# Feed-forward of a decoder layer: where the turn of the gated rows, the down product and its addition stand among the next batches' work

## The chip, the cores and the metric

The kernel runs on one core of a Trainium2 chip. A core has five engines with queues of their own: PE (TensorE, matrix products; its weight loads are listed as PEld), DVE (VectorE), ACT (ScalarE), POOL (GpSimd) and SP (SyncE, which here only starts transfers). Each engine takes its instructions strictly in the order in which they are written; engines wait for one another through semaphores. The metric is the time of one execution on the device in microseconds (us), as the median of several runs.

## What is computed

One decoder layer on 16 batches of 128 rows of 512 numbers: causal self-attention with 16 heads, banded cross-attention with 8 heads, and a feed-forward with quantised operands; each adds its result to x.

```python
x = x + attention(layernorm(x))
x = x + cross_attention(layernorm(x), ctx)
x = x + ffn(layernorm(x))

def bit_linear(x, w, g):          # of the feed-forward
    xn = rms_norm(x, g)
    s = 127 / clip(max(abs(xn)), 1e-5)          # by row
    return (clip(round(xn * s), -128, 127) / s) @ weight_quant(w).T
y = bit_linear(x, gate_w, g1)     # 512 -> 2 x 1408
gate, up = split(y, 2)
h = gate * sigmoid(gate) * up
out = bit_linear(h, down_w, g2)   # 1408 -> 512
```

The quantised rows and the ternary weights are whole numbers, so the products run in bf16, and the scales are multiplied in behind them.

## The kernel before

The core runs the self-attention, then the cross-attention, then the feed-forward. The change lies in the feed-forward alone. There the unit of work is one batch: 128 rows, one to a partition. The order of the work is written out by hand: each engine has a function `ffn_step(b)` with its instructions, and calls it for b = 0, 1, ... 17 (PE writes out the first batches one by one and enters `ffn_step` at b = 2). One call holds work of several batches: `real(b - 2)` and the like leave out what doesn't exist at either end. Names below are those of the profile.

What is done for one batch b, and by which engine:

- DVE makes x_xg (the normalised rows times a weight, `rows_weighted`, L1762), their row maxima x_amax and the scale (`rows_scale`); ACT scales and rounds them (x_xr, L1358); DVE clips them to whole numbers in bf16 (x_xq, L1785). PE turns them (`rows_turned`, L1194, 4 transposes into T) and ACT copies the turned rows to SBUF (x_xqT, L1369).
- The gate product is cut into three chunks c = 0, 1, 2 of 512, 512 and 384 columns (`gate_up(b, c)`, L1176). A chunk fills one half of a pair of PSUM buffers (Sm or Se, in turn) with 8 matmuls. ACT takes the silu of it (x_silu, L1344), DVE multiplies it with the other half (`hidden(b, c)`: x_h, L1796); these are called h(b,c) below. A chunk's buffers are free when the h of two chunks earlier is there.
- ACT sums the squares of each chunk of x_h (x_sq, L1352); POOL multiplies each chunk with the second norm's weight (x_hg, L1485); DVE takes its maximum (x_hparts, L1803), the whole maximum x_hmax, the mean square x_hms; POOL takes the root (x_rms, L1500); DVE makes the scale x_hscale (L1832).
- ACT scales and rounds the 1408 columns (x_hr, L1365, `hidden_rounded`), DVE clips them to bf16 (x_hq, L1839, `hidden_quantised`).
- PE turns x_hq (`hidden_turned`, L1186, 11 transposes into T), ACT copies the turned rows to SBUF (x_hqT, L1374).
- PE makes the down product (`down`, L1203, 11 matmuls into Bb), DVE adds it to the rows of x (`added`, X, L1844), and SP writes them out.

In `ffn_step(b)` the chunks of batch b stand beside the scales, the rounding and the quantising of batch b-1, the first steps of batches b+1 to b+3, and the last steps of an older batch. In the kernel before, PE turns x_hq of batch b-1 at the end of the call, makes the down product of b-2 behind chunk 0 of b, and DVE adds it ahead of the quantising of b-1.

Of the kernel before, what the change touches and what calls it, by code (L numbers as in the profile page):

```python
# [10 lines left out]
ACT = mybir.ActivationFunctionType  # L11
# [15 lines left out]
F = 1408  # L27
# [850 lines left out]
def real(b):  # L878

    return not isinstance(b, int) or 0 <= b < B  # L880


def cross_and_ffn(nc, t, dram, out, first, ctx):

    def sb(name, shape, dt, own=ctx):
        return own.enter_context(nc.sbuf_tensor(f"x_{name}", shape, dt))

    def sem(name):
        return ctx.enter_context(nc.semaphore(f"x_{name}"))
# [27 lines left out]
    with ExitStack() as later:  # L917
# [3 lines left out]
        hq, hqT = sb("hq", [P, F], BF16, later), sb("hqT", [P, F], BF16, later)  # L921
# [63 lines left out]
    hq_ready, t2_full, hqT_ready = sem("hq_ready"), sem("t2_full"), sem("hqT_ready")  # L985
# [14 lines left out]
    def wait(eng, signal, count):  # L1000

        if count > 0:
            eng.wait_ge(signal, count)

    @block.tensor
    def _(pe):
# [155 lines left out]
        def gate_up(b, c):  # L1162

            lo, hi = CHUNKS[c]
            n = NC * b + c
            wait(pe, xqT_ready, b + 1)
            wait(pe, h_ready, n - 1)
            if n == 0:
                wait(pe, w_clipped, len(PIECES))
                wait(pe, mx_ready, SLOTS * B)  # L1170
            if n == 1:
                wait(pe, ex_ready, SLOTS * B)
            for bank, at in ((Gb[n % 2], 0), (Ub[n % 2], F)):
                for k in range(KD):
                    w = k * 2 * F + at
                    mm = pe.matmul(bank[:, 0:hi - lo], xqT[b % 2][:, k * P:(k + 1) * P], gateQ[:, w + lo:w + hi],  # L1176
                                   start=(k == 0), stop=(k == KD - 1))
            mm.then_inc(gu_full, 1)

        def hidden_turned(b):  # L1180
            wait(pe, hq_ready, b + 1)
            wait(pe, hqT_ready, b)
            if b == 0:
                wait(pe, o_ready, B)
            for k in range(KF):
                mm = pe.transpose(T2[:, k * P:(k + 1) * P], hq[:, k * P:(k + 1) * P], t["ident_b"][:, :])  # L1186
            mm.then_inc(t2_full, 1)

        def rows_turned(b):
            wait(pe, xq_ready, b + 1)  # L1190
            wait(pe, xqT_ready, b)
            wait(pe, x_new, min(B, B - 2 + b))
            for k in range(KD):
                mm = pe.transpose(T1[:, k * P:(k + 1) * P], xq[:, k * P:(k + 1) * P], t["ident_b"][:, :])  # L1194
            mm.then_inc(t1_full, 1)

        def down(b):
            wait(pe, hqT_ready, b + 1)
            wait(pe, x_done, b)
            if b == 0:  # L1200
                wait(pe, gate_ready, B)
            for k in range(KF):
                mm = pe.matmul(Yb[:, :], hqT[:, k * P:(k + 1) * P], downQ[:, k * D:(k + 1) * D],  # L1203
                               start=(k == 0), stop=(k == KF - 1))
            mm.then_inc(y_full, 1)

        def ffn_step(b):
            if real(b):
                gate_up(b, 0)
            if real(b - 2):  # L1210
                down(b - 2)
            if real(b):
                gate_up(b, 1)
            if real(b + 1):
                rows_turned(b + 1)
            if real(b):
                gate_up(b, 2)
            if real(b - 1):
                hidden_turned(b - 1)

        first["tensor"](pe, beside)
        for s in range(5, SLOTS):
# [15 lines left out]
        last_product(B - 1)  # L1238
        gate_up(1, 2)
        rows_turned(2)  # L1240
        hidden_turned(0)
        for b in range(2, B + 2):
            ffn_step(b)

# [1 line left out]
    def _(act):  # L1246
# [88 lines left out]
        def silu_chunk(b, c):  # L1335
            lo, hi = CHUNKS[c]
            n = NC * b + c
            wait(act, gu_full, n + 1)
            wait(act, f1_ready, b + 1)
            if n == 0:  # L1340
                wait(act, w_whole, len(PIECES))
                wait(act, se_full, SLOTS * B)
            wait(act, h_ready, n - 1)
            act.activation(silu[n % 2][:, 0:hi - lo], Gb[n % 2][:, 0:hi - lo], ACT.Silu,  # L1344
                           scale=f1[:, b % 4:b % 4 + 1]).then_inc(silu_ready, 1)

        def squares(b, c):
            lo, hi = CHUNKS[c]
            wait(act, h_ready, NC * b + c + 1)
            wait(act, hms_ready, b)  # L1350
            wait(act, ss_ready, NC * b + c)
            act.activation(sq[:, 0:hi - lo], h[:, lo:hi], ACT.Square, scale=F ** -0.5 / 127.0,  # L1352
                           accum_out=ss[:, c:c + 1]).then_inc(ss_ready, 1)
# [6 lines left out]
        def hidden_rounded(b):  # L1360
            wait(act, hscale_ready, b + 1)
            wait(act, hq_ready, b)
            if b == 0:
                wait(act, se_full, SLOTS * B)
            act.activation(hr[:, :], hg[b % 2][:, :], ACT.Copy, bias=MAGIC, scale=hscale[:, 0:1]).then_inc(hr_ready, 1)  # L1365
# [3 lines left out]
            act.activation(xqT[b % 2][:, :], T1[:, 0:D], ACT.Copy).then_inc(xqT_ready, 1)  # L1369

        def ffn_step(b):
            if real(b - 2):
                wait(act, t2_full, b - 1)
                act.activation(hqT[:, :], T2[:, 0:F], ACT.Copy).then_inc(hqT_ready, 1)  # L1374
            if real(b - 1):
                squares(b - 1, 2)
            if real(b):
                silu_chunk(b, 0)
                squares(b, 0)
            if real(b - 1):  # L1380
                hidden_rounded(b - 1)
            if real(b + 2):
                rows_rounded(b + 2)
            if real(b):
                silu_chunk(b, 1)
            if real(b + 1):
                rows_copied(b + 1)
            if real(b):
                silu_chunk(b, 2)
                squares(b, 1)  # L1390
# [241 lines left out]
    def _(dve):  # L1632
# [55 lines left out]
        def statistics(b):  # L1688
            wait(dve, x_new, b + 1)
            dve.bn_stats(t["stats"][:, b, :], t["X"][:, b, :]).then_inc(n_stats, 1)  # L1690
# [96 lines left out]
        def hidden(b, c):  # L1787
            lo, hi = CHUNKS[c]
            n = NC * b + c
            wait(dve, silu_ready, n + 1)  # L1790
            if n == 0:
                wait(dve, w_whole, len(PIECES))
                wait(dve, se_full, SLOTS * B)
            wait(dve, ss_ready, NC * (b - 1) + c + 1)
            wait(dve, hg_ready, NC * (b - 1) + c + 1)
            dve.scalar_tensor_tensor(out=h[:, lo:hi], in0=Ub[n % 2][:, 0:hi - lo], scalar=f1[:, b % 4:b % 4 + 1],  # L1796
                                     in1=silu[n % 2][:, 0:hi - lo], op0=ALU.mult, op1=ALU.mult).then_inc(h_ready, 1)

        def hidden_maximum(b, c):
            lo, hi = CHUNKS[c]  # L1800
            wait(dve, hg_ready, NC * b + c + 1)
            wait(dve, hidden_link, 2 * b - 1)
            dve.tensor_reduce(hparts[:, c:c + 1], hg[b % 2][:, lo:hi], AX.X, ALU.max, apply_absolute_value=True).then_inc(hparts_ready, 1)  # L1803
# [37 lines left out]
        def added(b):  # L1841
            wait(dve, y_full, b + 1)
            wait(dve, f2_ready, b + 1)
            dve.scalar_tensor_tensor(out=t["X"][:, b, :], in0=Yb[:, :], scalar=f2[:, b % 2:b % 2 + 1], in1=t["X"][:, b, :],  # L1844
                                     op0=ALU.mult, op1=ALU.add).then_inc(x_done, 1)

        def ffn_step(b):
            if real(b - 1):
                hidden_maximum(b - 1, 2)
                whole_maximum(b - 1)  # L1850
                mean_square(b - 1)
            if real(b):
                hidden(b, 0)
            if real(b - 1):
                hidden_scale(b - 1)
            if real(b + 2):
                rows_scale(b + 2)
            if real(b - 2):
                added(b - 2)
            if real(b - 1):  # L1860
                hidden_quantised(b - 1)
            if real(b):
                hidden(b, 1)
            if b == 1:
                residual(B - 1)
                statistics(B - 1)
            if real(b + 2):
                rows_quantised(b + 2)
            if real(b):
                hidden_maximum(b, 0)  # L1870
                hidden(b, 2)
                hidden_maximum(b, 1)
                first_squares(b)
            if real(b + 3):
                rows_weighted(b + 3)
            if b == 2:
                variances(FIRST, B)
            if b == 4:
                variances_again(3, FIRST, B)
            if b == 6:  # L1880
                scales(4, FIRST, B)
# [190 lines left out]
```

## Time and profile before

| | us |
|---|---|
| median of 3 runs | 1101.44 (1100.49 to 1101.84) |
| profiled execution, its own time | 1103.72 |
| span of the profiled execution | 1101.7 |
| busy PE / DVE / ACT / POOL over the span | 1014.1 / 799.5 / 672.4 / 622.1 |
| the feed-forward's gate products | from 937 on |
| one batch of the feed-forward, 1020.05 to 1028.75 | 8.70 |

The profile shows one execution: for each instruction its engine, its line, its start and how long it took, and what released the engine when it had been idle. The time of the profiled execution holds the span and a little around it. An engine with many busy microseconds in the whole span need not be the one that sets the pace of a stretch; that is read from the stretch itself. "Granted clock" is the clock that TensorE had, as a share of the full 2.4 GHz.

### The profile page before, as it was taken

How to read it: one execution, taken by the hardware profiler on the slowest of the kernel's cores; microseconds unless marked ns; L12 is line 12 of the kernel's file. 1: busy time of each engine (PE TensorE's matmuls, PEld its weight loads, DVE VectorE, ACT ScalarE, POOL GpSimd, SP SyncE). 2: the span in 40 equal slices, each digit the busy share in tenths (PEclk: the TensorE clock that was granted, in tenths of full speed). 3: DMA queues.
4: the chain of work that ended last, by engine and by line, in shares of the span. 5: the costliest groups of instructions: out<-in, count | busy, mean ns of one | idle time of the engine just before them, and what ended most of it. 6: DMA issues, size and time to landing. Idle time of an engine off the chain costs nothing.

```text
span 1101.7 us, 25335 instructions
## 1 busy us (share of the span) xinstructions
PE 1014.1 (92%) x9636; PEld 773.2 (70%) x9636; DVE 799.5 (73%) x1447; ACT 672.4 (61%) x1220; POOL 622.1 (56%) x604
## 2 busy tenths in 40 slices
PE   4689999999999999999998789999999998699996
PEld 4577778888888888888876567766767765344443
DVE  6578776656666566677767667878887866799995
ACT  5544654544545454455576258777777756688785
POOL 2664675657656567565678445645454535555552
PEclk9789999999999999999999989999999998899999
DMA  9125452424232332424466678687887642000001
GB/s 340 71 98 209 180 206 103 166 91 153 95 136 103 130 119 111 154 103 179 157 229 160 165 169 188 174 192 180 181 191 171 132 101 58 10 30 29 30 30 39
DMA packets 51145, 147.69 MB, mean 134 GB/s; under 512 B 10448, under 2 KB 24272, under 8 KB 39760
## 3 DMA queue, kind: packets, MB, share of 16 engines
q1 hardware_dynamic: 42432, 87.32, 29.6%
q0 software_dynamic: 8064, 58.72, 14.4%
q8 instruction: 80, 1.31, 0.5%
q14 instruction: 41, 0.34, 0.1%
q10 hardware_dynamic: 528, 0.00, 0.0%
HBM read 120.46 MB, written 25.17 MB: 132 GB/s over the span
## 4 chain that ended last, share of the span: by engine, by line
PE 56%; issue 11%; DVE 11%; POOL 9%; DMA 6%; ACT 5%; SPq 1%; POOLq 0%; DVEq 0%; ACTq 0%
PE Qb L233 4%; PE Qb L235 4%; PE Qb L234 4%; PE XY L1078 4%; PE Yb L318 4%; PE Yb L320 4%; PE Yb L319 4%; POOL x_hg L1485 3%; DMA x_K<-k_parts 3%; PE Sm L1016 3%; PE Se L1024 3%; PE Sm L1024 3%; PE Se L1016 2%; DVE a_turned L702 2%; POOL a_ql L570 2%
## 5 line engine op out<-in xcount | busy, mean ns | idle before, releaser
L1654 DVE TENSOR_REDUCE x_mx<-Sm 128x4 f32<-128x768 f32 x128 | 122.3, 955 | 63.2 <-PE Sm L1024 62.2
L233 PE MATMUL Qb<-a_xTh,WqH 128*128 128x256 f32 x512 | 147.0, 287 | 3.9 <-DVE a_vl L762 3.7
L234 PE MATMUL Qb<-a_xTl,WqH 128*128 128x256 f32 x512 | 146.3, 286 | 0.0
L235 PE MATMUL Qb<-a_xTh,WqL 128*128 128x256 f32 x512 | 146.2, 285 | 0.0
L588 POOL TENSOR_TENSOR a_pr<-a_pr_plain,a_ph 128x512 fp32r<-128x512 f32 x64 | 83.5, 1305 | 104.4 <-ACT a_ph L403 104.4
L702 DVE TENSOR_TENSOR a_turned<-Qb,sinS 64x512 f32<-64x512 f32 (+1 forms) x144 | 94.9, 659 | 60.0 <-PE Qb L235 43.7
L570 POOL TENSOR_TENSOR a_ql<-a_rot,a_qh 128x512 fp32r<-128x512 f32 x64 | 84.0, 1317 | 95.8 <-ACT a_qh L423 95.6
L415 ACT ACTIVATE Lb<-Lb 128x512 f32<-128x512 f32 x64 | 37.2, 582 | 164.2 <-PE Ob L305 164.2
L1252 ACT ACTIVATE x_ex<-Se 128x768 f32<-128x768 f32 x128 | 103.9, 812 | 52.9 <-PE Se L1024 52.7
L318 PE MATMUL Yb<-a_WoH,a_oH 128*128 128x512 f32 x256 | 103.8, 405 | 2.8 <-POOL a_oN L566 2.7
L233 PEld LDWEIGHTS Qb<-a_xTh,WqH 128*128 128x128 f32 x512 | 99.6, 194 | 7.7 <-issue 3.2
L320 PE MATMUL Yb<-a_WoH,a_oN 128*128 128x512 f32 x256 | 101.4, 396 | 0.0
L319 PE MATMUL Yb<-a_WoL,a_oH 128*128 128x512 f32 x256 | 101.1, 395 | 0.0
L234 PEld LDWEIGHTS Qb<-a_xTl,WqH 128*128 128x128 f32 x512 | 99.3, 194 | 2.5
L235 PEld LDWEIGHTS Qb<-a_xTh,WqL 128*128 128x128 f32 x512 | 99.4, 194 | 0.0
L566 POOL TENSOR_TENSOR a_oN<-a_oN_plain,a_oH 128x512 fp32r<-128x512 f32 x64 | 84.5, 1320 | 1.3 <-ACT a_oH L395 1.3
L1485 POOL TENSOR_TENSOR x_hg<-x_h,x_g 128x512 f32<-128x512 f32 (+1 forms) x48 | 58.2, 1213 | 45.9 <-DVE x_h L1796 44.9
L718 DVE TRANSPOSE_TENSOR_REDUCE a_rmax<-Sb 128x16 f32<-128x512 f32 x64 | 45.6, 712 | 49.1 <-PE Sb L285 49.0
L597 POOL TENSOR_TENSOR Dg<-ident,a_negm 32x512 fp32r<-32x512 f32 x64 | 66.5, 1040 | 13.2 <-DVE a_negm L725 10.5
L1016 PE MATMUL Sm<-x_band,ident_b 128*64 128x256 bf16 x512 | 53.4, 289 | 13.8 <-DVE x_mx L1654 9.5
L423 ACT ACTIVATE a_qh<-a_rot 128x512 fp32r<-128x512 f32 x64 | 40.4, 632 | 41.8 <-DVE a_rot L713 41.1
L732 DVE TENSOR_TENSOR a_oN_plain<-Ob,a_rl 128x512 f32<-128x512 f32 x64 | 43.8, 684 | 29.1 <-ACT a_rl L419 29.1
(211 smaller groups left out, 2805.0 us busy)
## 6 DMA issues: line engine op xcount, KB each, us to landing
a_WoH<-wo_parts POOLq DMA_DIRECT2D x28, 1024.0 KB, 5.2
a_WoL<-wo_parts POOLq DMA_DIRECT2D x28, 1024.0 KB, 7.1
x_K<-k_parts SPq DMA_DIRECT2D x32, 256.0 KB, 7.6
q_parts<-x_qp SPq DMA_DIRECT2D x16, 384.0 KB, 3.0
k_parts<-x_kp SPq DMA_DIRECT2D x16, 384.0 KB, 3.6
x_Q<-q_parts SPq DMA_DIRECT2D x16, 384.0 KB, 5.5
a_w_stage<-in_gateT SPq DMA_DIRECT2D x8, 704.0 KB, 4.1
x_w_stage<-in_gateT SPq DMA_DIRECT2D x8, 704.0 KB, 4.8
```

The lines of the kernel that those rows point to most:

```text
L233: pe.matmul(out, w_hi(k), xTh[:, k, :], start=(k == 0), stop=False)
L234: pe.matmul(out, w_hi(k), xTl[:, k, :], start=False, stop=False)
L235: mm = pe.matmul(out, w_lo(k), xTh[:, k, :], start=False, stop=(k == KD - 1))
L318: pe.matmul(Yb[s % 2][:, :], high, WoH[u % 2][:, i, :], start=(i == 0), stop=False)
L319: pe.matmul(Yb[s % 2][:, :], high, WoL[u % 2][:, i, :], start=False, stop=False)
L320: mm = pe.matmul(Yb[s % 2][:, :], low, WoH[u % 2][:, i, :], start=False, stop=(i == HG - 1))
L570: pool.tensor_tensor(rot_dst(False, True, par, r), rbuf(par, r)[:, 0:rot_width(r)], rot_dst(True, False, par, r).bitcast(F32), ALU.subtrac ...
L702: dve.tensor_tensor(dst[to:to + hi - lo, 0:width].rearrange("p (j c) -> p j c", c=P), bank[lo:hi, 0:width].rearrange("p (j c) -> p j c", c=P),
L1016: pe.matmul(at, t["ident_b"][:, TS * hh:TS * hh + TS], masks, start=True, stop=True, skip_group_check=True)
L1252: act.activation(ex[:, (PAIRS * b + p) % RING, 4 * hf * WIN:4 * (hf + 1) * WIN].rearrange("p (j c) -> p j c", j=2), Se[:, :, 0:2 * WIN], A ...
L1485: pool.tensor_tensor(hg[b % 2][:, lo:hi], h[:, lo:hi], g2[:, lo:hi], ALU.mult).then_inc(hg_ready, 1)
L1654: dve.tensor_reduce(mx[:, half, at:at + 4].rearrange("p (j a) -> p j a", j=2), Sm[:, :, 0:2 * WIN].rearrange("p j (a c) -> p j a c", a=2), ...
```

## The change

Three things are put elsewhere; no instruction is added or left out.

1. PE: the turn of x_hq of batch b-2 stands behind chunk 0 of batch b (it stood at the end of the call before, ahead of that chunk), and the down product of b-2 behind chunk 1 and the turn of x_xq (it stood behind chunk 0).
2. ACT: the copy x_hqT of batch b-2 stands behind the silu of chunk 0 of batch b (it stood at the start of the call, ahead of the squares of chunk 2 of b-1).
3. DVE: the addition of the down product of b-2 stands behind h(b,2) (it stood behind the scale of the rows of b+2, ahead of x_hq of b-1).

```diff
@@ -1208,15 +1208,15 @@
             if real(b):
                 gate_up(b, 0)
             if real(b - 2):
-                down(b - 2)
+                hidden_turned(b - 2)
             if real(b):
                 gate_up(b, 1)
             if real(b + 1):
                 rows_turned(b + 1)
+            if real(b - 2):
+                down(b - 2)
             if real(b):
                 gate_up(b, 2)
-            if real(b - 1):
-                hidden_turned(b - 1)
 
         first["tensor"](pe, beside)
         for s in range(5, SLOTS):
@@ -1238,7 +1238,6 @@
         last_product(B - 1)
         gate_up(1, 2)
         rows_turned(2)
-        hidden_turned(0)
         for b in range(2, B + 2):
             ffn_step(b)
 
@@ -1369,13 +1368,14 @@
             act.activation(xqT[b % 2][:, :], T1[:, 0:D], ACT.Copy).then_inc(xqT_ready, 1)
 
         def ffn_step(b):
-            if real(b - 2):
-                wait(act, t2_full, b - 1)
-                act.activation(hqT[:, :], T2[:, 0:F], ACT.Copy).then_inc(hqT_ready, 1)
             if real(b - 1):
                 squares(b - 1, 2)
             if real(b):
                 silu_chunk(b, 0)
+            if real(b - 2):
+                wait(act, t2_full, b - 1)
+                act.activation(hqT[:, :], T2[:, 0:F], ACT.Copy).then_inc(hqT_ready, 1)
+            if real(b):
                 squares(b, 0)
             if real(b - 1):
                 hidden_rounded(b - 1)
@@ -1855,8 +1855,6 @@
                 hidden_scale(b - 1)
             if real(b + 2):
                 rows_scale(b + 2)
-            if real(b - 2):
-                added(b - 2)
             if real(b - 1):
                 hidden_quantised(b - 1)
             if real(b):
@@ -1869,6 +1867,9 @@
             if real(b):
                 hidden_maximum(b, 0)
                 hidden(b, 2)
+            if real(b - 2):
+                added(b - 2)
+            if real(b):
                 hidden_maximum(b, 1)
                 first_squares(b)
             if real(b + 3):
```

DVE, batch 12 of the feed-forward, from the row scale to the third maximum. Before:

```order
L1780 TENSOR_SCALAR x_ascale<-x_binv,scale 128x1
L1844 SCALAR_TENSOR_TENSOR X<-Bb,x_f,X 128x512
L1839 TENSOR_SCALAR x_hq<-x_hr 128x1408
L1796 SCALAR_TENSOR_TENSOR x_h<-Se,x_f,x_silu 128x512
L1785 TENSOR_SCALAR x_xq<-x_xr 128x512
L1803 TENSOR_REDUCE x_hparts<-x_hg 128x1
L1796 SCALAR_TENSOR_TENSOR x_h<-Sm,x_f,x_silu 128x384
L1803 TENSOR_REDUCE x_hparts<-x_hg 128x1
L1808 TENSOR_SCALAR x_hsum<-x_ss 128x1
L1762 SCALAR_TENSOR_TENSOR x_xg<-X,mv,x_g 128x512
L1803 TENSOR_REDUCE x_hparts<-x_hg 128x1
```

and with the change:

```order
L1780 TENSOR_SCALAR x_ascale<-x_binv,scale 128x1
L1839 TENSOR_SCALAR x_hq<-x_hr 128x1408
L1796 SCALAR_TENSOR_TENSOR x_h<-Se,x_f,x_silu 128x512
L1785 TENSOR_SCALAR x_xq<-x_xr 128x512
L1803 TENSOR_REDUCE x_hparts<-x_hg 128x1
L1796 SCALAR_TENSOR_TENSOR x_h<-Sm,x_f,x_silu 128x384
L1844 SCALAR_TENSOR_TENSOR X<-Bb,x_f,X 128x512
L1803 TENSOR_REDUCE x_hparts<-x_hg 128x1
L1808 TENSOR_SCALAR x_hsum<-x_ss 128x1
L1762 SCALAR_TENSOR_TENSOR x_xg<-X,mv,x_g 128x512
L1803 TENSOR_REDUCE x_hparts<-x_hg 128x1
```

The addition, X, has moved from ahead of x_hq and the second gated chunk to behind the third gated chunk (128x384); all other rows keep their order.

ACT, from the squares of the second chunk of batch 9 to x_xr in the call for batch 10. Before:

```order
L1352 ACTIVATE x_sq,x_ss<-x_h 128x512
L1374 ACTIVATE x_hqT<-T 128x1408
L1352 ACTIVATE x_sq,x_ss<-x_h 128x384
L1344 ACTIVATE x_silu<-Sm,x_f 128x512
L1352 ACTIVATE x_sq,x_ss<-x_h 128x512
L1365 ACTIVATE x_hr<-x_hg,x_hscale 128x1408
L1358 ACTIVATE x_xr<-x_xg,x_ascale 128x512
```

and with the change (its lines are counted one or three off, for the text above them has moved):

```order
L1351 ACTIVATE x_sq,x_ss<-x_h 128x512
L1351 ACTIVATE x_sq,x_ss<-x_h 128x384
L1343 ACTIVATE x_silu<-Sm,x_f 128x512
L1377 ACTIVATE x_hqT<-T 128x1408
L1351 ACTIVATE x_sq,x_ss<-x_h 128x512
L1364 ACTIVATE x_hr<-x_hg,x_hscale 128x1408
L1357 ACTIVATE x_xr<-x_xg,x_ascale 128x512
```

The copy x_hqT has moved behind the squares of the third chunk and the silu of the next batch's first chunk; it now stands right ahead of the squares of that chunk and of x_hr.

PE, one batch, from the turn of x_hq on. Before:

```order
L1186 MATMUL T<-ident_b,x_hq 128x128 x11
L1176 MATMUL Se<-x_gateQ,x_xqT 128x512 x8
L1203 MATMUL Bb<-x_downQ,x_hqT 128x512 x11
L1176 MATMUL Sm<-x_gateQ,x_xqT 128x512 x8
L1194 MATMUL T<-ident_b,x_xq 128x128 x4
L1176 MATMUL Se<-x_gateQ,x_xqT 128x384 x8
L1186 MATMUL T<-ident_b,x_hq 128x128 x11
```

and with the change, from the first chunk on:

```order
L1176 MATMUL Se<-x_gateQ,x_xqT 128x512 x8
L1186 MATMUL T<-ident_b,x_hq 128x128 x11
L1176 MATMUL Sm<-x_gateQ,x_xqT 128x512 x8
L1194 MATMUL T<-ident_b,x_xq 128x128 x4
L1203 MATMUL Bb<-x_downQ,x_hqT 128x512 x11
L1176 MATMUL Se<-x_gateQ,x_xqT 128x384 x8
```

The turn of x_hq was followed by a batch's first chunk and the down product; it now follows that chunk, and the down product stands between the second chunk and the third.

## Rows read from the trace of the kernel before

**Rows 1.** Busy time of each engine by stretch; columns as in the first line.

```profile
core 0: us, PE busy (x) PEld busy (x) DVE busy (x) ACT busy (x) POOL busy (x), PEclk, DMA share, GB/s
978.00:1059.00 81.00, 78.35 (x465) 38.07 (x463) 78.54 (x191) 66.86 (x121) 42.85 (x59) 1.00 0.08 31
```

**Rows 2.** Waits, 1016.3 to 1059.8 us: who <- whom, us in total, times, longest.

```profile
...
PEld T L1186 <- DVE x_hq L1839: 2.7, 5, 0.6
PEld Bb L1203 <- ACT x_hqT L1374: 2.6, 5, 0.5
...
```

**Rows 3.** Timeline of DVE, one batch: start us, us, engine, line, operation [idle <-releaser].

```profile
1020.05 0.75 DVE L1796 SCALAR_TENSOR_TENSOR x_h<-Sm,x_f,x_silu 128x512 f32<-128x512 f32 x1
...
1021.25 0.21 DVE L1832 TENSOR_SCALAR x_hscale<-x_hinv,x_rms 128x1 f32<-128x1 f32 x1
...
1022.67 0.74 DVE L1844 SCALAR_TENSOR_TENSOR X<-Bb,x_f,X 128x512 f32<-128x512 f32 x1
1023.32 0.89 DVE L1839 TENSOR_SCALAR x_hq<-x_hr 128x1408 bf16<-128x1408 f32 x1
1024.18 0.75 DVE L1796 SCALAR_TENSOR_TENSOR x_h<-Se,x_f,x_silu 128x512 f32<-128x512 f32 x1
...
1027.15 0.86 DVE L1762 SCALAR_TENSOR_TENSOR x_xg<-X,mv,x_g 128x512 f32<-128x512 f32 x1
...
1028.75 0.75 DVE L1796 SCALAR_TENSOR_TENSOR x_h<-Se,x_f,x_silu 128x512 f32<-128x512 f32 x1
```

**Rows 4.** Timeline of ACT beside it.

```profile
1020.84 0.63 ACT L1352 ACTIVATE x_sq<-x_h 128x512 f32<-128x512 f32 x1 [1.51 <-DVE x_h L1796]
...
1021.49 1.47 ACT L1365 ACTIVATE x_hr<-x_hg,x_hscale 128x1408 f32<-128x1408 f32 x1
1022.87 0.71 ACT L1358 ACTIVATE x_xr<-x_xg,x_ascale 128x512 f32<-128x512 f32 x1
1023.48 0.67 ACT L1344 ACTIVATE x_silu<-Se,x_f 128x512 f32<-128x512 f32 x1
...
1025.61 1.34 ACT L1374 ACTIVATE x_hqT<-T 128x1408 bf16<-128x1408 bf16 x1
```

**Rows 5.** Timeline of PE beside it: turn, first chunk, down product.

```profile
1024.27 0.79 PE L1186 MATMUL T<-ident_b,x_hq 128*128 128x128 bf16 x11 [0.17 <-DVE x_hq L1839]
1025.08 1.89 PE L1176 MATMUL Se<-x_gateQ,x_xqT 128*128 128x512 bf16 x8
1027.00 2.55 PE L1203 MATMUL Bb<-x_downQ,x_hqT 128*128 128x512 bf16 x11
```

**Rows 6.** Line 1762: shortest/median/longest in ns; then POOL's x_hg, from the timeline.

```profile
L1762 DVE SCALAR_TENSOR_TENSOR x_xg<-X,mv,x_g x16: 736/856/1774, 925.8 to 1062.0; 128x512 f32<-128x512 f32 x16
...
1025.01 2.45 POOL L1485 TENSOR_TENSOR x_hg<-x_h,x_g 128x512 f32<-128x512 f32 x2 [2.44 <-DVE x_h L1796]
```

**Rows 7.** Timeline at batch 2 and start of batch 3, PE and DVE.

```profile
963.37 2.78 PE L1176 MATMUL Sm<-x_gateQ,x_xqT 128*128 128x512 bf16 x8
...
966.91 0.75 DVE L1796 SCALAR_TENSOR_TENSOR x_h<-Sm,x_f,x_silu 128x512 f32<-128x512 f32 x1 [0.36 <-ACT x_silu L1344]
...
976.01 0.75 DVE L1796 SCALAR_TENSOR_TENSOR x_h<-Se,x_f,x_silu 128x512 f32<-128x512 f32 x1
```

**Rows 8.** Timeline of DVE and PE, batches 13 to 15; then busy time of the last stretch.

```profile
1071.32 0.55 DVE L1803 TENSOR_REDUCE x_hparts<-x_hg 128x1 f32<-128x384 f32 x1 [0.26 <-POOL x_hg L1485]
...
1075.09 0.89 DVE L1839 TENSOR_SCALAR x_hq<-x_hr 128x1408 bf16<-128x1408 f32 x1 [0.88 <-ACT x_hr L1365]
...
1080.19 0.75 DVE L1796 SCALAR_TENSOR_TENSOR x_h<-Se,x_f,x_silu 128x512 f32<-128x512 f32 x1 [0.33 <-ACT x_silu L1344]
...
1094.20 4.23 PE L1203 MATMUL Bb<-x_downQ,x_hqT 128*128 128x512 bf16 x11 [1.44 <-ACT x_hqT L1374]
...
1094.20:1098.50 4.30, 4.23 (x11) 1.30 (x11) 0.03 (x1) 0.00 (x0) 0.00 (x0) 0.60 0.00 0
```

## The prediction

> **What bounds the kernel now.** I read the busy time by stretches first, then the waits, then one batch of the feed-forward engine by engine, then both ends of that stage. Only the feed-forward is touched by the change; it runs from about 937 us to the end, sixteen batches. Between 978 and 1059 us the granted TensorE clock is full and VectorE (DVE) is busy for 78.54 of 81.00 us, 97% [rows 1]. The list of waits of that stretch has rows for PE, ACT and POOL and none for DVE; PE waits twice in each batch, for the quantised rows x_hq before it turns them and for their copy x_hqT before the down product, 2.7 and 2.6 us in five batches, 1.06 us in one [rows 2]. So PE's two waits are what the change can remove, and they are waits of an engine that is not the bound.
>
> Now one batch, 1020.05 to 1028.75 us, 8.70 us long [rows 3]. I call its rows by the batch b whose gate chunks are worked on. It has two halves. Half A goes from the start of the first gated chunk h(b,0), 1020.05, to that of h(b,1), 1024.18: 4.13 us. Half B goes from there to the next batch's h(b+1,0), 1028.75: 4.57 us. In half A DVE does h(b,0), the scales, the addition X of batch b-2 (1022.67, and 0.65 us to the next start) and the quantising x_hq (1023.32) [rows 3]. Beside it ACT has a chain of its own: the squares start when h(b,0) ends (1020.84, after 1.51 us of idling), x_hr starts at 1021.49, when x_hscale of DVE has just ended too (1021.25 + 0.21 = 1021.46), x_xr follows at 1022.87 and silu of chunk 1 at 1023.48, which ends at 1024.15 [rows 3, 4]. h(b,1) needs that silu and starts at 1024.18. DVE itself is done with x_hq at 1023.32 + 0.89 = 1024.21. The reader is to see this: **both chains arrive within 0.06 us of each other**, so half A is held by DVE's own work and by ACT's chain at once, each of 4.13 us. Half B is DVE's own work, unbroken.
>
> **The change, part by part.** No instruction is added or taken away; three things move within a batch.
>
> *The addition on DVE* leaves half A for half B (behind h(b,2)). In A DVE has 0.65 us less to do, but h(b,1) still waits for silu, and ACT's chain has not a link fewer: squares, x_hr, x_xr, silu, all behind h(b,0). x_hr starts no sooner, since x_hscale and the squares stand where they stood. So A stays at 4.13 us and DVE idles in it: x_hq can start when x_hr ends (1021.49 + 1.47 = 1022.96), ends near 1023.87, and about 0.3 us pass before silu ends; as much passes before x_hq. In B the addition comes on top: 4.57 + 0.65 = 5.22 us. That is the main term: +0.65 us in a batch.
>
> *One thing comes back in B.* x_xg takes 0.86 us here and 0.74 at its quickest [rows 3, 6]. In this batch it starts at 1027.15, while POOL's pair of x_hg runs to 1025.01 + 2.45 = 1027.46 [rows 3, 6], and it ends at 1028.01, 0.55 us after that. With the addition ahead of it it starts 0.65 us later against h(b,1), at what was 1027.80, when POOL's pair is over, for POOL's start hangs on h(b,1) and h(b,2), which keep their places. So it should take 0.74: -0.12 us. The two ends of this term are 0 and -0.12; I take -0.12, because an end 0.55 us behind POOL's marks POOL as what holds it. The Trainium skill, SBUF — State Buffer, section "Who interferes with whom", says that a VectorE instruction with two SBUF inputs and a GpSimd one that reads SBUF exclude each other for a whole instruction, while one with a single SBUF input goes free. The end 0.55 us after POOL's agrees. By that rule the moved addition (one input in PSUM, one in SBUF) would pay nothing for its new place beside POOL's second x_hg, and its batch would be 9.23 us; without the rule 9.35.
>
> *The turn and its copy.* On PE the turn of x_hq now stands behind the next-but-one batch's first gate product, the down product behind the second; on ACT the copy x_hqT stands between silu(b,0) and the squares of h(b,0), where ACT idles 1.51 us [rows 4]. Does it fit? Count from h(b,0) = 0 with a batch of 9.23 us. h(b,1) ends at 4.13 + 0.75 = 4.88, which frees the bank for the first gate product of b+1: 4.94 to 6.83 (1.89 us) [rows 5]. The turn (0.79) ends near 7.65, the copy (1.34) near 9.05 [rows 4, 5]. The squares behind it are due when h(b+1,0) ends, 9.23 + 0.75 = 9.98. Cover 0.9 us: the copy costs nothing, and PE's down product (2.55) [rows 5] starts at about 9.5, behind the second gate product, without a wait. What is late next if that cover went is ACT's whole chain of half A. The gate product's bank is freed by h(b,1), so PE idles once, some 0.9 us, instead of twice. x_hq(b-1) on DVE waits for the turn of b-2, over long before. POOL's and SP's queues keep their order; each result row leaves some us later.
>
> **The sum.** A batch changes by 0.65 - 0.12 = +0.53 us, wherever x_xg and the addition both stand in it. Batches 3 to 12: 10 x 0.53 = 5.3 us. Batch 2 is the first with a turn, and PE is late there: h(2,0) at 966.91 had already waited 0.36 us for silu [rows 7], so turn and copy find no cover and push the squares by 0.2 to 0.45 us; the down product then holds up the third gate product by about 0.3 us. With +0.53 that is about +1.2 us (0.6 to 1.6) between 966.91 and h(3,0) at 976.01 [rows 7]. Batch 13 has no x_xg, and 0.26 us of its half B were a wait for POOL [rows 8], which the addition fills: 0.65 - 0.26, and about 0.1 less for what stands around it, +0.3 us. In batches 14 and 15 DVE waits in half A anyway (0.88 us for x_hr, [rows 8]), and in half B it waits for silu (0.33 us, [rows 8]), because the copy stands ahead of it; this wait goes, the addition comes: I count +0.1 for both. The end is the chain scale, x_hr, x_hq, turn, copy, down product, addition, untouched: 0. Total 5.3 + 1.2 + 0.3 + 0.1 = **+6.9 us**. The profiled execution took 1103.72 us (span 1101.7), 0.2% over the median 1101.44; 6.9 us on its span gives 1108.6, and on the median **1108.3 us**, the forecast.
>
> The last down product runs 4.23 us at a granted clock of 0.60 [rows 8] where the same eleven matmuls take 2.55 at the full one [rows 5]: a place in which 1.7 us can come back or not, as the idle time of PE before it is cut otherwise. I leave it as it is and put it into the range.
>
> **The rivals.**
>
> *VectorE stays packed (not slower).* Place: the start of h(b,1). If silu of chunk 1 could come 0.65 us sooner, A would shrink by what B gains and only x_xg's gain were left: 11 x -0.12 = -1.3, with some +0.5 in batch 2: 1100.6 us. It decides as soon as ACT's chain from the end of h(b,0) is shorter than 2.8 us instead of 3.4. For it: DVE shows no wait for silu now. Against it: silu ends at 1024.15 [rows 4], and no row of that chain is moved. Chance 0.07.
>
> *PE's waits are the bound (faster).* If the two waits [rows 2] were what spaces the batches, 14 x 1.06 = 15 us would go: 1086 us. Against it: DVE has no wait in that stretch. Chance 0.04.
>
> *PE's single idle stretch lowers its clock (much slower).* Now the granted clock is 1.00 with PE's idle time in two pieces [rows 1, 2]. At a lower clock the first gate product has a row of 2.78 us in batch 2 [rows 7], the turn about 1.4 (an estimate, 0.79 stretched likewise); copy and squares then come about 0.5 us after they are due: 13 x 0.4 to 0.5, about 1114 us. Against it: the clock stays at 1.00 in spite of two pieces a batch [rows 1, 2], and their sum hardly changes (some 0.9 us for 1.06). The Trainium skill, TensorE: Matmul & The Clock Gate, section "Part 1: The HAM clock gate", has the array throttled by default and released by activity; which way that falls with one idle piece a batch, no row here shows. Chance 0.06.
>
> That the change does not do what it says is out: the order of the instructions on PE, ACT and DVE shows all three moves.
>
> **How the numbers follow.** Forecast 0.83, rivals 0.07, 0.04, 0.06. Low end: -1.7 for a quick last down product, -0.6 in batch 2, some tenths at the end: 1105.5. High end: x_xg stays slow (11 x 0.12 = 1.3), +0.4 in batch 2, half a microsecond for a slow product near the end: 1110.5. All rivals lie outside; they are 0.17 together. What a measurement can tell from no change is 0.2%, 2.2 us. Faster 0.04; within it 0.07, the packed VectorE; slower 0.89.
>
> **What would show it.** Right: batches of about 9.23 us; h(b,0) to h(b,1) still 4.13; DVE waiting some 0.3 us for x_hr before x_hq and again for silu before h(b,1); x_xg at 0.74; no PE wait for x_hq and x_hqT. Wrong: half A under 4 us (first rival), a granted clock under 1.00 between 980 and 1060 us (third), or ACT's squares starting more than 0.1 us after h(b,0) has ended, which would mean that the copy is late.

## The result, and the profile after

The changed kernel took 1106.24 us in the median of six runs (1104.9 to 1108.26), the kernel before 1101.92 beside it: the ratio is 1.0036, 95% interval 1.0022 to 1.005. **Slower by 4.3 us**, where +6.9 was forecast; 1106.24 lies in the range of 1105.5 to 1110.5. The profiled execution of the changed kernel took 1106.33 us (span 1104.3; before 1101.7).

The first view is DVE's timeline of one batch; it answers to [rows 3]. Batch 8 starts at 1022.12 and the next at 1031.23.

```profile
1025.07 0.89 DVE L1839 TENSOR_SCALAR x_hq<-x_hr 128x1408 bf16<-128x1408 f32 x1 [0.25 <-ACT x_hr L1364]
1026.26 0.75 DVE L1796 SCALAR_TENSOR_TENSOR x_h<-Se,x_f,x_silu 128x512 f32<-128x512 f32 x1 [0.29 <-ACT x_silu L1343]
...
1027.85 0.61 DVE L1796 SCALAR_TENSOR_TENSOR x_h<-Sm,x_f,x_silu 128x384 f32<-128x384 f32 x1
1028.38 0.74 DVE L1844 SCALAR_TENSOR_TENSOR X<-Bb,x_f,X 128x512 f32<-128x512 f32 x1
1029.03 0.68 DVE L1803 TENSOR_REDUCE x_hparts<-x_hg 128x1 f32<-128x512 f32 x1
...
1029.75 0.75 DVE L1762 SCALAR_TENSOR_TENSOR x_xg<-X,mv,x_g 128x512 f32<-128x512 f32 x1
...
1031.23 0.75 DVE L1796 SCALAR_TENSOR_TENSOR x_h<-Se,x_f,x_silu 128x512 f32<-128x512 f32 x1
```

Half A is 1026.26 - 1022.12 = 4.14 us (before 4.13), half B 4.97 (before 4.57), the batch 9.11. DVE, which had no wait here, now has two in half A, for x_hr and for silu. From the third chunk to x_hparts there are now 1.18 us, with the addition between them. In the kernel before the same two rows, which do not stand among the rows ahead of the prediction, are 0.65 us apart:

```profile
1025.78 0.61 DVE L1796 SCALAR_TENSOR_TENSOR x_h<-Sm,x_f,x_silu 128x384 f32<-128x384 f32 x1
1026.43 0.69 DVE L1803 TENSOR_REDUCE x_hparts<-x_hg 128x1 f32<-128x512 f32 x1
```

In the changed kernel the addition follows that chunk at 0.53 us. And POOL's product of the second chunk, whose maximum this x_hparts takes, ends at 1025.01 + 1.38 = 1026.39, 0.04 us ahead of it:

```profile
1025.01 1.38 POOL L1485 TENSOR_TENSOR x_hg<-x_h,x_g 128x512 f32<-128x512 f32 x1 [2.44 <-DVE x_h L1796]
```

So 0.12 us of the 0.65 was a wait for POOL's x_hg, which the profile does not print as idle time, and the addition now fills it.

ACT and PE beside it (they answer to [rows 4, 5]): the copy, the squares of the next batch, the turn and the down product.

```profile
1029.69 1.34 ACT L1377 ACTIVATE x_hqT<-T 128x1408 bf16<-128x1408 bf16 x1
1032.02 0.63 ACT L1351 ACTIVATE x_sq<-x_h 128x512 f32<-128x512 f32 x1 [0.98 <-DVE x_h L1796]
...
1027.37 1.67 PE L1176 MATMUL Se<-x_gateQ,x_xqT 128*128 128x512 bf16 x7 [1.20 <-DVE x_h L1796]
1028.88 0.78 PE L1186 MATMUL T<-ident_b,x_hq 128*128 128x128 bf16 x11
...
1031.44 2.54 PE L1203 MATMUL Bb<-x_downQ,x_hqT 128*128 128x512 bf16 x11
```

The copy is done 0.98 us before DVE's h lets the squares start, and PE's one wait is for DVE's h too. It is printed as 1.20 us, but the trace has seven of that product's eight matmuls, and its weight loads start at 1027.12: about 1.0 us. The two waits of [rows 2] are gone. The busy time by stretch and line 1762 answer to [rows 1] and [rows 6]:

```profile
978.00:1059.00 81.00, 69.11 (x434) 36.74 (x441) 74.26 (x181) 65.65 (x115) 41.19 (x56) 1.00 0.08 31
```

```profile
L1762 DVE SCALAR_TENSOR_TENSOR x_xg<-X,mv,x_g x16: 739/746/1745, 925.6 to 1066.2; 128x512 f32<-128x512 f32 x16
```

DVE fell from 78.54 to 74.26 busy us and the clock stayed at 1.00; x_xg's median fell from 856 to 746 ns. Now batch 2, PE and ACT ([rows 7]):

```profile
961.98 2.40 PE L1176 MATMUL Sm<-x_gateQ,x_xqT 128*128 128x512 bf16 x7 [0.92 <-ACT x_xqT L1368]
964.18 1.38 PE L1186 MATMUL T<-ident_b,x_hq 128*128 128x128 bf16 x11
965.35 2.32 PE L1176 MATMUL Se<-x_gateQ,x_xqT 128*128 128x512 bf16 x8
...
965.59 1.34 ACT L1377 ACTIVATE x_hqT<-T 128x1408 bf16<-128x1408 bf16 x1 [0.48 <-PE T L1186]
966.84 0.62 ACT L1351 ACTIVATE x_sq<-x_h 128x512 f32<-128x512 f32 x1
```

```profile
964.00:966.00 2.00, 2.00 (x14) 1.48 (x13) 1.96 (x6) 1.09 (x2) 0.56 (x1) 0.50 0.03 8
```

The turn takes 1.38 us where it takes 0.78 in the loop, the gate products 2.40 (seven matmuls of eight) and 2.32 for 1.89, and the granted clock of 964 to 966 us is 0.50. h(2,0) ended at 965.94, and the squares start 0.9 us later, behind the copy: the sign of a late copy that the prediction named, in this batch. Batch 2 is 10.85 us long, before 9.10. Last the end ([rows 8]):

```profile
1092.47 4.01 PE L1203 MATMUL Bb<-x_downQ,x_hqT 128*128 128x512 bf16 x10 [2.85 <-ACT x_hqT L1377]
1096.31 0.78 PE L1186 MATMUL T<-ident_b,x_hq 128*128 128x128 bf16 x11
1098.53 2.55 PE L1203 MATMUL Bb<-x_downQ,x_hqT 128*128 128x512 bf16 x11 [1.44 <-ACT x_hqT L1377]
```

The slow down product is now that of batch 14, off the path; the last one takes 2.55 us instead of 4.23. From h(15,0) to the last product are 1098.53 - 1084.53 = 14.00 us, before 14.01.

**Where the span went**, both profiles: start of h(0,0) 1.13 us sooner (nothing there was changed), batches 0 and 1 together -0.59, batch 2 +1.75, batches 3 to 12 +4.09, batch 13 +0.18, batch 14 +0.04, the rest -1.74. Sum +2.6, which is the spans' difference. In these two profiles batch 2 and the end cancel. The kernel before had a stretch of half clock as well (0.50 from 962 to 964 us); it lay in its batch 1, which took 10.84 us there and 10.23 in the profile of the first experiment below, at full clock.

### The profile page after: what moved, and what is told of

Its sections match the earlier page's. It is cut to its first block, busy times and chain, and to the rows that moved or that the text cites. A ratio compares the mean times of both kernels' runs of the same rounds, so it can differ in the third digit from the quotient of the medians.

```text
span 1104.3 us, 25319 instructions
## 1 busy us (share of the span) xinstructions
PE 1009.2 (91%) x9620; PEld 776.3 (70%) x9636; DVE 798.4 (72%) x1447; ACT 676.3 (61%) x1220; POOL 622.8 (56%) x604
## 4 chain that ended last, share of the span: by engine, by line
PE 57%; DVE 15%; issue 9%; DMA 8%; ACT 6%; POOL 4%; SPq 2%; DVEq 0%; ACTq 0%; POOLq 0%
PE Qb L233 4%; PE Qb L235 4%; PE Qb L234 4%; DMA x_K<-k_parts 4%; PE Yb L318 4%; PE XY L1078 4%; PE Yb L320 4%; PE Yb L319 4%; PE Sm L1016 3%; PE Se L1024 2%; PE Sm L1024 2%; PE Se L1016 2%; DVE a_turned L702 2%; DMA k_parts<-x_kp 2%; POOL a_ql L570 2%
```

## Experiments

Four kernels ran beside the kernel before on one chip (its median there 1101.46 us, 25 runs), four more on another (1100.98, 31 runs). Each ratio is to the kernel before.

### The addition alone

```diff
-            if real(b - 2):
-                added(b - 2)
             if real(b - 1):
                 hidden_quantised(b - 1)
...
                 hidden(b, 2)
+            if real(b - 2):
+                added(b - 2)
+            if real(b):
                 hidden_maximum(b, 1)
```

> The kernel before with only the addition on VectorE moved behind the third gated chunk; PE and ACT keep their old order. Loop theory (half A is held by ACT's chain, half B by VectorE's work, so the addition costs its length where it went): h(b,0) to h(b,1) stays 4.13 us, half B grows from 4.57 to about 4.98, batch 9.11 us, time some 4.5 to 5 us above the kernel before. Rival (the loss comes from the moved turn, copy and down product): batch 8.70 us and no change of the time.

Measured: 1105.68 us, ratio 1.0037 (1.0024 to 1.005). Batches are 9.10 to 9.11, half A 4.13, with DVE's two waits as in the changed kernel:

```profile
1033.61 0.89 DVE L1839 TENSOR_SCALAR x_hq<-x_hr 128x1408 bf16<-128x1408 f32 x1 [0.25 <-ACT x_hr L1365]
1034.79 0.75 DVE L1796 SCALAR_TENSOR_TENSOR x_h<-Sm,x_f,x_silu 128x512 f32<-128x512 f32 x1 [0.29 <-ACT x_silu L1344]
...
1097.96 4.87 PE L1203 MATMUL Bb<-x_downQ,x_hqT 128*128 128x512 bf16 x11 [1.44 <-ACT x_hqT L1374]
```

So the moved addition makes the whole loss in the loop, and, within the intervals, the same slowdown on the median as the full change. The last down product stayed slow (4.87 us).

### Turn, copy and down product alone

```diff
# the changed kernel with the addition back in its old place
             if real(b + 2):
                 rows_scale(b + 2)
+            if real(b - 2):
+                added(b - 2)
             if real(b - 1):
                 hidden_quantised(b - 1)
...
-            if real(b - 2):
-                added(b - 2)
```

> The changed kernel with the addition put back to its old place, ahead of the quantising. Loop theory: nothing is left in half B, but now the addition has to wait for a down product that PE makes later; in the changed kernel's trace the down product ends 6.97 us after h(b,1) has, and the addition's old slot comes 6.44 us after it. VectorE waits about 0.5 us for PE in each batch and half A grows to about 4.8: batch 9.3 to 9.4 us, time 7 to 10 us above the kernel before. Rival (the moves on PE and ACT cost nothing but the start, the addition's place is all): batch 8.70 us, time 1 to 1.5 us above.

Measured: 1110.34 us, ratio 1.0081 (1.0053 to 1.011). From batch 8 to 11 a batch is 9.21 to 9.23, a little under the 9.3 to 9.4 expected, with half A 4.65 to 4.66 and half B back at 4.56 to 4.57: DVE stands before the addition until the down product is there. Some earlier batches lose less (batch 5 takes 8.75).

```profile
1031.44 0.75 DVE L1844 SCALAR_TENSOR_TENSOR X<-Bb,x_f,X 128x512 f32<-128x512 f32 x1 [0.50 <-PE Bb L1203]
...
1086.54 0.75 DVE L1844 SCALAR_TENSOR_TENSOR X<-Bb,x_f,X 128x512 f32<-128x512 f32 x1 [2.20 <-PE Bb L1203]
```

In batches 14 and 15 that wait is 2.2 us. From h(2,0) to the end of the span the profile is 7.2 us longer than that of the kernel before; the median, of four runs from 1107.36 to 1112.28, is 8.9 us higher. A down product one chunk later therefore needs an addition moved with it; the two moves belong together, though the pair brings nothing either.

### An addition of 8 columns in either place

```diff
# out, in0 and in1 of the addition; the second kernel is the changed one with the same cut
-out=t["X"][:, b, :], in0=Yb[:, :]
+out=t["X"][:, b, 0:8], in0=Yb[:, 0:8]
```

> The kernel before with the addition cut to 8 of its 512 columns (the other 504 columns of the result are left without the feed-forward), in its old place. Loop theory: the addition costs nothing there, since ACT's chain holds half A at 4.13 us; VectorE then shows waits for x_hr and for silu, batch 8.70 us, time within 1 us of the kernel before. Rival (VectorE's sum of work is the pace): each batch loses about 0.53 us, batch 8.2, time about 7 us lower.

> The changed kernel with the addition cut to 8 of its 512 columns (the other 504 columns of the result are left without the feed-forward), in its new place. Loop theory: the addition costs its whole length there, so half B loses about 0.5 us: 4.98 to about 4.45, batch about 8.6, time about 7 us below the changed kernel, 2 to 3 us below the kernel before. Rival (the place of the addition is not the loss): batch 9.1 as in the changed kernel.

Measured: in the old place 1101.28 us, 0.9998 (0.9981 to 1.0016), batch 8.70: **the whole addition costs nothing there**. In the new place 1100.3 us, 0.9993 (0.9978 to 1.0009), where 2 to 3 us below the kernel before was expected, and batch 8.70 for 8.6:

```profile
1023.06 0.61 DVE L1796 SCALAR_TENSOR_TENSOR x_h<-Sm,x_f,x_silu 128x384 f32<-128x384 f32 x1
1023.58 0.21 DVE L1844 SCALAR_TENSOR_TENSOR X<-Bb,x_f,X 128x8 f32<-128x8 f32 x1
1023.72 0.68 DVE L1803 TENSOR_REDUCE x_hparts<-x_hg 128x1 f32<-128x512 f32 x1
...
1024.43 0.87 DVE L1762 SCALAR_TENSOR_TENSOR x_xg<-X,mv,x_g 128x512 f32<-128x512 f32 x1
```

The short addition starts 0.52 us after the third chunk, and x_hparts still only 0.66 after it, as in the kernel before without any addition there. POOL's x_hg ends 0.05 us ahead of it here too: what holds x_hparts is POOL, and the short addition merely fills the wait. x_xg, that early again, takes 0.87 us once more. In the new place the full addition thus costs 9.11 - 8.70 = 0.41 us.

This run also parts batch 2 from the change. Its PE order is that of the changed kernel, but its clock was full in that stretch, and the copy is in time, for the squares wait for DVE's h and not for it:

```profile
962.00:964.00 2.00, 2.00 (x19) 1.29 (x18) 1.97 (x5) 1.82 (x4) 0.85 (x1) 1.00 0.00 0
```

```profile
962.44 0.78 PE L1186 MATMUL T<-ident_b,x_hq 128*128 128x128 bf16 x11
963.05 1.89 PE L1176 MATMUL Se<-x_gateQ,x_xqT 128*128 128x512 bf16 x8
964.92 0.63 ACT L1351 ACTIVATE x_sq<-x_h 128x512 f32<-128x512 f32 x1 [0.33 <-DVE x_h L1796]
```

Batch 2 is 9.14 us long here, before 9.10. The next experiment, with the whole addition and at full clock as well, has a half B of 5.41 us in batch 2, where the addition alone has 5.40 and the changed kernel 5.91.

### Silu ahead of x_xr on ACT

```diff
# ACT of the changed kernel
-            if real(b + 2):
-                rows_rounded(b + 2)
             if real(b):
                 silu_chunk(b, 1)
+            if real(b + 2):
+                rows_rounded(b + 2)
```

> The changed kernel with one more move: on ACT the silu of chunk 1 stands ahead of x_xr instead of behind it. Theory (half A of a batch is held by ACT's chain from the end of h(b,0) on, now that DVE idles there for 0.25 us before x_hq and 0.29 us before h(b,1)): with x_xr's 0.62 us out of the chain ahead of h(b,1), that half is held by DVE's x_hq instead, which ends about 3.8 us after the start of h(b,0); half A 3.8 us instead of 4.13, half B stays 4.97, batch about 8.8 instead of 9.11, and the time some 3 to 4 us below that of the changed kernel, about 1102.5. Rival (the batch is held elsewhere: by PE or by POOL): the batch stays at 9.1 and the time at 1106.

Measured: 1099.07 us, ratio 0.999 (0.9975 to 1.0004); the changed kernel stood at 1.0036. Half A is 3.75 us, half B 4.97, the batch 8.72. With x_xr out of the chain, x_hq is followed by h at once:

```profile
1025.84 0.89 DVE L1839 TENSOR_SCALAR x_hq<-x_hr 128x1408 bf16<-128x1408 f32 x1 [0.25 <-ACT x_hr L1364]
1026.64 0.75 DVE L1796 SCALAR_TENSOR_TENSOR x_h<-Sm,x_f,x_silu 128x512 f32<-128x512 f32 x1
```

So ACT's chain did hold half A, and x_xr was 0.38 us of what it held. With it gone the batch is as long as in the kernel before, and this kernel and the kernel before are as fast as one another within the interval. Twelve batches of 0.38 us are 4.6 us; the ratios are some 5 us apart, with intervals of 1.5 us to either side.

### x_xg in the slot that the addition left

```diff
# the kernel before, with the addition behind h(b,2) as above, and two buffers xg
             if real(b + 2):
                 rows_scale(b + 2)
+            if real(b + 3):
+                rows_weighted(b + 3)
             if real(b - 1):
                 hidden_quantised(b - 1)
...
-            if real(b + 3):
-                rows_weighted(b + 3)
```

> The kernel before with the addition behind h(b,2), as in the change, and in its old place, ahead of x_hq, the weighted rows x_xg of batch b+3, for which x_xg gets a second buffer. Theory (what DVE does ahead of x_hq is covered by ACT's x_hr and silu, while all that stands behind h(b,1) costs its full time): half A stays 4.13 us, half B loses x_xg and gains the addition, which also fills the wait for POOL: about 4.3 instead of 4.57, batch about 8.45 instead of 8.70, time 2.5 to 3 us below the kernel before, about 1099. Rival (DVE's total work sets the batch, wherever it stands): batch 8.70, time unchanged at 1101.5.

Measured: 1099.37 us, ratio 0.9988 (0.9976 to 1.0001), where -2.5 to -3 us was expected. The loop did what was expected, half A 4.13, half B 4.31 to 4.32, most batches 8.43 to 8.45:

```profile
1025.55 0.74 DVE L1763 SCALAR_TENSOR_TENSOR x_xg<-X,mv,x_g 128x512 f32<-128x512 f32 x1
1026.21 0.89 DVE L1840 TENSOR_SCALAR x_hq<-x_hr 128x1408 bf16<-128x1408 f32 x1
1027.06 0.75 DVE L1797 SCALAR_TENSOR_TENSOR x_h<-Sm,x_f,x_silu 128x512 f32<-128x512 f32 x1
...
1029.18 0.74 DVE L1845 SCALAR_TENSOR_TENSOR X<-Bb,x_f,X 128x512 f32<-128x512 f32 x1
1029.84 0.68 DVE L1804 TENSOR_REDUCE x_hparts<-x_hg 128x1 f32<-128x512 f32 x1
```

From 1005 to 1032 us DVE shows no wait for ACT or POOL. Batches 3 to 12 together are 1.90 us shorter than before (86.01 for 87.91), not 2.5: batch 3 is 8.78, and batch 9 8.80, with 0.30 us in which DVE waits for nothing that the profile shows. The median, 1.6 us below the kernel before, agrees with that, but its interval reaches no change. This run alone does not refute the rival. DVE has the same instructions, but x_xg takes 0.74 us here for 0.86, and the 0.12 us of waiting for POOL are gone; 8.70 less both is 8.46, so a batch set by DVE's total would look the same. What refutes it is the short addition in the old place, where DVE had half a microsecond less to do and the batch stayed at 8.70.

### Work for PE near the end

```diff
# the kernel before; the product goes to a gate buffer that nobody reads
+        def kept_busy(n):
+            wait(pe, h_ready, NC * B)
+            for k in range(n):
+                pe.matmul(Gb[1][:, :], xqT[1][:, 0:P], gateQ[:, 0:512], start=True, stop=True)
...
                 down(b - 2)
+            if b == B:
+                kept_busy(6)
...
                 hidden_turned(b - 1)
+            if b == B:
+                kept_busy(5)
```

> The kernel before with eleven more matmuls of 512 columns on PE near the end, whose result nobody reads: six behind the down product of batch 14 and five behind the turn of batch 15, in places where PE otherwise idles. Theory (the last down product runs at half the clock for a part because of PE's idle time ahead of it): it takes 2.55 us instead of 4.2 to 4.9, and the time is 1.7 to 2.3 us below the kernel before. Rival (the slow last product does not hang on what PE did before): it takes 4.2 to 4.9 us still and the time is that of the kernel before.

> The two edits before this one together: the addition behind h(b,2) with x_xg in its old place, and the eleven more matmuls at the end. If both theories hold, the gains add up, since one lies in the loop and one behind it: batch about 8.45 us, last down product 2.55 us, time about 4.5 us below the kernel before, about 1097. If the loop's rival holds, -1.7 to -2.3 us; if the end's rival holds, -2.5 to -3.

Measured: 1100.51 us, ratio 0.9996 (0.9983 to 1.0009), for the matmuls alone. In the profile they do what was expected:

```profile
1092.85 1.24 PE L1210 MATMUL Se<-x_gateQ,x_xqT 128*128 128x512 bf16 x5
1094.45 2.55 PE L1203 MATMUL Bb<-x_downQ,x_hqT 128*128 128x512 bf16 x11 [0.36 <-ACT x_hqT L1383]
```

From h(15,0) to the end of the span are 19.76 us, before 21.51. But the median moved by 0.5 us, not by 1.7. Together with x_xg in the slot, expected at -4.5: 1098.11 us, ratio 0.9977 (0.9966 to 0.9989), the last product 2.55 again, where the kernel with x_xg alone shows 4.88 at half the clock:

```profile
1087.94:1092.82 4.88, 4.88 (x11) 1.50 (x11) 0.00 (x0) 0.00 (x0) 0.00 (x0) 0.50 0.02 4
```

That is 1.3 us below the kernel with x_xg alone, and it is the one version that the runs show to be **faster than both kernels**, by 2.9 us against the kernel before. That PE's work ahead of it makes the last product quick is shown in two profiles; what it is worth in the time is not settled (for the matmuls alone, anything from 1.9 us less to 1.0 us more). A guess that was not tested: the last product may not be slow in every execution of the kernel before, whose profiled one (1103.72) was 2.3 us above its median. Against it, all four profiles with that order on PE and no more matmuls show it slow.

## Why the prediction was right, and where a size was off

- **What bounds the kernel: right, with one flaw.** Half A stayed at 4.13, with the two waits forecast at 0.3 each (0.25 and 0.29), and fell to 3.75 when ACT's chain was cut. The flaw is the phrase that half B was DVE's own work, "unbroken": 0.12 us of it was a wait for POOL.
- **The main term: right in kind, mis-sized.** I put the addition at +0.65 us, its distance from start to start. It was +0.53, since it fills that wait ahead of x_hparts. The short addition in the new place shows the wait, and the full one gives the rest. I had taken just such a wait off in batch 13 [rows 8] and had not looked for it in the other batches, where the profile prints none and only the starts and POOL's ends tell.
- **x_xg back at 0.74: right**, -0.12 us. A batch is thus +0.53 - 0.12 = +0.41 instead of +0.53; over ten batches 4.1 us for 5.3. This is 1.2 of the 2.6 us by which the forecast was too high. The Trainium skill, SBUF — State Buffer, section "Who interferes with whom", says that a VectorE instruction with two SBUF inputs contends with a GpSimd one that reads SBUF, and that one with at most one SBUF input, outside the two-port modes, does not. The traces agree: x_xg takes 0.86 to 0.87 beside POOL's pair and 0.74 clear of it, while the addition, with one input in PSUM, takes 0.74 at 1028.38 in the changed kernel, beside this pair, as in its old place.

```profile
1027.09 2.46 POOL L1485 TENSOR_TENSOR x_hg<-x_h,x_g 128x512 f32<-128x512 f32 x2 [2.44 <-DVE x_h L1796]
```

- **Turn, copy and down product free in the loop: right.** Cover 0.98 us for a forecast of 0.9, PE's single wait about 1.0 for 0.9, clock 1.00; with the addition late, the loop is the same with these moves or without them (9.11 and 9.10).
- **Batch 2, +1.2 (0.6 to 1.6): wrong; that the profile comes near it is luck.** It grew by 1.75, above the upper bound, of which 0.41 to 0.44 is the addition (9.54 in the kernel that moves it alone). The rest is the late copy (half A 4.94, +0.84) and the third chunk held up by PE (+0.5; ACT's silu waits 1.02 us for PE there, and h(2,2) 0.41 us for that silu). Both go with the half clock around 964 to 966 us in that execution: in the run at full clock, with the same order on PE and ACT and the short addition, the batch is 0.04 longer than before, so only the addition's 0.4 would be left, under the lower bound. I had taken a slow stretch [rows 7] for a lasting trait of that place.
- **Batches 13 and 14: right.** +0.18 for +0.3, and +0.04 for +0.1.
- **The end, 0: right for its chain** (14.00 for 14.01 us), but the last product became 1.7 us shorter in the profile, which I had put into the range and not into the forecast. The profiles with the changed order on PE show it at 2.55 and batch 14's at 3.5 to 4.0; those with the order before show it at 4.2 to 4.9 and batch 14's at 2.55, and with PE given more work both at 2.55. What in the changed order makes it quick was not tested. The Trainium skill, TensorE: Matmul & The Clock Gate, section "Part 1: The HAM clock gate", has the array throttled unless it is kept active; the rows with eleven more matmuls agree, as far as a profile goes.
- **What stays open** is how the other 1.4 us divide. The loop and batches 13 and 14 give 4.3 us, the measured difference, whose interval is 2.4 to 5.5; batch 2 and the end would then cancel on the median. In the two profiles they do, as +1.75 and -1.74; 0.4 for the addition in batch 2 and some tenths at the end would do so too. The addition alone is alike: +4.2 us on the median, and 4.2 from the loop and batches 13 and 14 of its profile. No run shows how often each occurs. If they cancel, the measured time lies in the range, near its low end, in part by luck.
- **The rivals fell.** Half A did not shrink, so VectorE did not stay packed; PE's waits went and nothing was gained; the clock did not fall in the loop.

## What to carry to other kernels

A loop's instruction has no price of its own: this addition cost nothing where another engine's chain covered it and 0.41 us a batch a few rows further on. Before moving one, find for each half of the loop which engine arrives last, and compare the distances between starts with those of the same pair without a wait, since the wait of 0.12 us here was not printed. And if a move opens a gap, put something into it: with x_xg there the same move of the addition turned from +0.41 to -0.26 us a batch.

## What was not expected of the hardware

TensorE's clock at the two ends of this stage moves whole microseconds without any change of the work. The turn takes 0.78 or 1.38 us in batch 2, and the down product 2.55 or up to 4.88, from one profiled execution or order of the matmuls to the next, with the loop between them always at 1.00.
